# A two-layer transformer block on one core: the second attention with float32 probabilities and the value product in column tiles

**Profile.** The page is one execution under the profiler, slowest core; times in us unless marked ns, Lnnn a source line. Parts: engine busy times, 40 slices in busy tenths (PEclk is TensorE's granted clock), DMA queues, the critical chain, the costliest instruction groups (busy, mean ns, idle before and its releaser), DMA issues. The chain is left out here.

```text
span 1971.7 us, 80604 instructions
## 1 busy us (share of the span) xinstructions
PE 1641.8 (83%) x34082; PEld 1342.7 (68%) x34082; DVE 1537.5 (78%) x2818; ACT 1238.8 (63%) x2411; POOL 1257.4 (64%) x994
## 2 busy tenths in 40 slices
PE   1699999999865424989899998999989999948996
PEld 1466666666634213989899898998989989834553
DVE  7766666666678848899999999999899998554555
ACT  1355445544545423979789787887978878814444
POOL 0155555555556412887878887887878878816943
PEclk8799999999977667999999999999999999968998
DMA  3000000000000492011101111010111000040001
GB/s 101 1 2 1 0 0 0 0 0 0 0 1 1 148 315 61 9 31 31 30 8 28 31 31 31 21 30 18 28 30 32 20 18 12 4 135 1 1 1 43
DMA packets 119577, 61.99 MB, mean 31 GB/s; under 512 B 58720, under 2 KB 116576, under 8 KB 119296
## 3 DMA queue, kind: packets, MB, share of 16 engines
q1 hardware_dynamic: 118064, 55.28, 10.2%
q0 software_dynamic: 672, 2.10, 0.3%
q10 hardware_dynamic: 560, 0.26, 0.1%
HBM read 32.06 MB, written 25.56 MB: 29 GB/s over the span
## 5 line engine op out<-in xcount | busy, mean ns | idle before, releaser
L1213 POOL TENSOR_TENSOR PL<-PF,PH 128x512 f16<-128x512 f32 x512 | 659.7, 1306 | 194.5 <-ACT PF L1339 194.1
L1337 ACT ACTIVATE PH<-B 128x512 f16<-128x512 f32 x512 | 305.7, 597 | 115.3 <-PE B L1283 115.1
L1358 DVE TENSOR_TENSOR S1L<-A,S1H 128x512 f16<-128x512 f32 x512 | 331.2, 678 | 46.1 <-ACT S1H L1329 46.0
L1329 ACT CAST S1H<-A 128x512 f16<-128x512 f32 x512 | 302.2, 590 | 88.5 <-PE A L1259 87.9
L1278 PEld LDWEIGHTS B<-qd,toep_bwd 128*128 128x128 f16 x8192 | 280.5, 96 | 63.0 <-issue 3.3
L1283 PE MATMUL B<-idh,S1L 128*128 128x64 f16 x4096 | 310.6, 194 | 0.0
L1283 PE MATMUL B<-idh,S1H 128*128 128x64 f16 x4096 | 310.0, 193 | 0.0
L1339 ACT ACTIVATE PF<-B 128x512 f32<-128x512 f32 x512 | 303.0, 592 | 0.7
L1365 DVE TENSOR_REDUCE mq<-S1H 128x16 f32<-128x2048 f16 x128 | 290.7, 2271 | 0.0
L1278 PE MATMUL B<-qd,toep_bwd 128*128 128x32 f16 x8192 | 285.6, 177 | 0.0
L1253 PE MATMUL A<-kbd,qst 128*128 128x128 f16 x2048 | 203.6, 223 | 92.0 <-DVE kd L1422 36.2
(11 more groups left out here) (265 smaller groups left out, 4378.8 us busy)
## 6 DMA issues: line engine op xcount, KB each, us to landing
q_stack<-hs SPq DMA_DIRECT2D x16, 256.0 KB, 3.5
q_groups<-hx SPq DMA_DIRECT2D x16, 256.0 KB, 3.3
k_stack<-hs SPq DMA_DIRECT2D x16, 256.0 KB, 3.3
k_groups<-hx SPq DMA_DIRECT2D x16, 256.0 KB, 3.3
S<-k_groups SPq DMA_DIRECT2D x32, 128.0 KB, 2.6
qst<-q_stack SPq DMA_DIRECT2D x16, 256.0 KB, 3.4
kbd<-k_stack SPq DMA_DIRECT2D x64, 64.0 KB, 2.0
S<-q_groups SPq DMA_DIRECT2D x32, 128.0 KB, 2.9
```

The source lines that it names most:

```text
L1213: nc.gpsimd.tensor_tensor(PL[:, g, r, :, o], PF[:, j % NP32], PH[:, g, r, :, o], ALU.subtract).then_inc(pl_ok, 1)
L1329: nc.scalar.copy(S1H[:, t % 2, :, i * KC:(i + 1) * KC], A[i % NA][:, :].rearrange("p (h c) -> p h c", h=H1)).then_inc(s1_hi, 1)
L1337: nc.scalar.activation(PH[:, g, r, :, half * QC:(half + 1) * QC], bank, ACT.Exp, scale=SM1)
L1358: nc.vector.tensor_tensor(S1L[:, t % 2, :, o], A[i % NA][:, :].rearrange("p (h c) -> p h c", h=H1), S1H[:, t % 2, :, o], ALU.subtract).the ...
```

**Starting point.**

| what | us |
|---|---|
| time, median of 3 (lowest to highest) | 1981.16 (1972.22 to 1981.78) |
| profiled execution: span | 1971.7 |
| TensorE busy in the span | 1641.8 (83%) |
| VectorE | 1537.5 (78%) |
| ScalarE | 1238.8 (63%) |
| GpSimd | 1257.4 (64%) |
| second attention: first product of L1253 to last of L1299 | 748.7 to 1728.3 |
| exponential to float16, L1337, 512 times | 305.7, mean 0.597 |
| exponential to float32, L1339, 512 times | 303.0, mean 0.592 |
| low half on GpSimd, L1213, 512 times | 659.7, mean 1.306 |
| largest of the scores on VectorE, L1365, 128 times | 290.7, mean 2.271 |
| diagonal on VectorE, L1384, 64 times | 126.5, mean 1.977 |
| key spread on VectorE, L1422, 32 times | 101.4, mean 3.176 |

**Computes.**

```python
scores = jnp.einsum('bhqd,bhkd->bhqk', q, k)
dist_idx = pos_l - pos_r + M - 1             # M = 128; an index past the table's 255 rows is clamped
pos_emb = dist_emb[dist_idx]
rel_q = jnp.einsum('bhld,lrd->bhlr', q, pos_emb)
rel_k = jnp.einsum('bhrd,lrd->bhlr', k, pos_emb)
probs = softmax((scores + rel_q + rel_k) / sqrt(D))
ctx = jnp.einsum('bhqk,bhkd->bhqd', probs, v)
```

**Patch.** The exponential is taken once, to float32; the low half and its subtraction go. The value product is turned: a float32 stationary operand of 32 columns holds values and ones, the probabilities move, and four heads go to four column tiles of the array. The context comes out channel-first and is turned back by two float32 products per tile. The row bound becomes one row of rel_q's contraction: it is flattened by a small product and sent into that row by four transfers per tile. The last row of the distance table is subtracted from the tables and added to the bias of q and taken from that of k, so rel_k needs no product for far keys, and rel_q for far tiles is one product. The final scores lag nine slots instead of four, and key and query spreads go to GpSimd. The row maximum is taken pairwise.

```diff
+                nc.vector.tensor_tensor(bqk[:, 0:1], bqk[:, 0:1], dT[:, NDIST - 1:NDIST], ALU.add).then_inc(bias_ok, 1)
+                nc.vector.tensor_tensor(bqk[:, 1:2], bqk[:, 1:2], dT[:, NDIST - 1:NDIST], ALU.subtract).then_inc(bias_ok, 1)
...
+                nc.gpsimd.tensor_tensor(tf[:, :, :], tf[:, :, :], bc_last(far[:, :], TW), ALU.subtract).then_inc(sub_ok, 1)
...
-    LAG = 4
+    LAG = 9
+    FLAT = 3
+    SPREAD = 4
+    PV0 = LAG + 3
+    DONE = PV0 + SLOTS
...
+        def far_keys(t, r):
+            return t * P - (r + JG - 1) >= M_REL - 1
...
+                def shift(b, t):
+                    sp.wait_ge(mt_ok, tiles(b, t) + 1)
+                    for j in range(JG):
+                        sp.dma_start(qc[32 * j:32 * j + 1, :, t * 32:(t + 1) * 32],
+                                     mT[:, t % 2, j * 32:(j + 1) * 32]).then_inc(m_in, 16)
...
+                    pool.wait_ge(m_in, (tiles(b, t) + 1) * 16 * JG)
                     wait_for(pool, b_ready, slots(b, t - 1))
...
-                            nc.gpsimd.tensor_tensor(PL[:, g, r, :, o], PF[:, j % NP32], PH[:, g, r, :, o],
-                                                    ALU.subtract).then_inc(pl_ok, 1)
...
+                    near = [a for a in range(KC // JG) if not far_keys(t, i * KC + a * JG)]
...
-                    for a in range(KC // JG):
+                    for a in near:
...
+                def flatten(b, t):
+                    pe.wait_ge(mx_ok, tiles(b, t) + 1)
+                    wait_for(pe, c_ready, tiles(b, t) - 1)
+                    nc.tensor.matmul(O[t % 2][0:H1, 0:P], mx[:, :], ident[:, :].rearrange("p (a j) -> p j a", j=JG),
+                                     start=True, stop=True).then_inc(mt_ready, 1)
...
-                    nc.tensor.matmul(bank[:, :], ones_bf[:, :], dm[:, g, :, half * QC:(half + 1) * QC],
-                                     start=True, stop=False, skip_group_check=True)
...
+                    if t - r >= 2:
+                        nc.tensor.matmul(bank[:, :], bwd[:, 0:P], qd[:, t % 2, g * HG:(g + 1) * HG, half * QC:(half + 1) * QC],
+                                         start=True, stop=False, skip_group_check=True)
+                    else:
+                        for a in range(QC // JG):
...
+                def values(b, t, n):
+                    r, g, p = split(n)
+                    if p == 0:
+                        pe.wait_ge(p_ready, slots(b, t) + n + 2)
...
+                    for j in range(NQ):
+                        h = 2 * j + p
+                        mm = nc.tensor.matmul(O[t % 2][32 * j:32 * j + 32, g * P:(g + 1) * P],
+                                              VS[:, r, g * HG + h, :], PF[:, r % 2, g, h, :],
+                                              start=(n == 0), stop=(r == LT - 1 and p == 1),
+                                              skip_group_check=True, tile_position=(0, 32 * j))
...
+                def turn(b, t):
+                    pe.wait_ge(ot_ok, tiles(b, t) + 1)
+                    for g in range(NHG):
+                        mm = nc.tensor.matmul(O[t % 2][:, (NHG + g) * P:(NHG + g + 1) * P], OT[:, g * P:(g + 1) * P],
+                                              ident[:, :], start=False, stop=(g == NHG - 1), skip_group_check=True)
...
-                        nc.scalar.activation(PH[:, g, r, :, half * QC:(half + 1) * QC], bank, ACT.Exp, scale=SM1)
-                        wait_for(act, pl_ok, slots(b0, t0) + j + 1 - NP32)
-                        nc.scalar.activation(PF[:, j % NP32], bank, ACT.Exp, scale=SM1).then_inc(p_ready, 1)
...
+                        wait_for(act, pv_done, pvs(b0, t0) + (r - 2) * NHG + g + 1)
+                        nc.scalar.activation(PF[:, r % 2, g, :, half * QC:(half + 1) * QC], vb3(B[j % NB]), ACT.Exp,
+                                             scale=SM1).then_inc(p_ready, 1)
...
-                    nc.vector.tensor_reduce(mq[:, q, :], S1H[:, t % 2, :, q * P:(q + 1) * P], AX.X, ALU.max)\
+                def widest(b, t, k):
...
+                    nc.vector.tensor_tensor(mw[:, :, :], a, S1H[:, t % 2, :, k * PW:(k + 1) * PW], ALU.max)\
                         .then_inc(mx_step, 1)
```

More of the change, by code:

```diff
@@ L787, in l1_prepare @@
         hx = sb("hx", [P, 4, 2, 512], F16, st)
-        vf = sb("vf", [P, 2, 4, H1, D1], F32, st)
-        vo = sb("vo", [P, 2, 4, H1, DV], F16, st)
+        vf = sb("vf", [P, 2, 4, DIM], F32, st)
+        far = sb("far", [P, 2], F32, st)
         rb = sb("rb", [P, TILES, H1], F32, st)
@@ L802, in l1_prepare @@
         abs_ok, rp_ok, rb_ok, rb_out = (sem(n) for n in ("abs_ok", "rp_ok", "rb_ok", "rb_out"))
-        vp_ok, vf_ok, vh_ok, vo_ok, vones = (sem(n) for n in ("vp_ok", "vf_ok", "vh_ok", "vo_ok", "vones"))
+        vp_ok, vf_ok = sem("vp_ok"), sem("vf_ok")
+        bias_ok, far_ok, sub_ok = sem("bias_ok"), sem("far_ok"), sem("sub_ok")
         v_out = [sem("v_out0"), sem("v_out1")]
@@ L806, in l1_prepare, with grouped @@
         NCK = TOK // 512
-        def grouped(i, half):
-            return (hx[:, i, half].rearrange("p (j a) -> p j a", j=JG),
+        def grouped(n, half):
+            i, place = n % 4, half if n % 2 else 1 - half
+            return (hx[:, i, place].rearrange("p (j a) -> p j a", j=JG),
                     hs[:, i, half].rearrange("p (a j) -> p j a", j=JG))
@@ L1102, in back, with lagged @@
             return None if isinstance(b, int) and b == 0 else (b - 1, t - n + LT)
-        def behind(b, t, i):
-            at = back(b, t, 1 if i >= LAG else 2)
-            return at and (*at, (i - LAG) % SLOTS)
+        def lagged(b, t, i, lag):
+            for n in range(4):
+                k = i + n * SLOTS - lag
+                if 0 <= k < SLOTS:
+                    at = back(b, t, n)
+                    return (*at, k) if at and at[1] < LT else None
+            return None
         def split(j):
-            return j // UC, j % UC // 2, j % 2
+            return j // 4, j % 4 // 2, j % 2
@@ L1120, in slots, with pvs @@
         def slots(b, t):
             return b * (LT * SLOTS) + t * SLOTS
[L1123 to L1139, removed]
+        def pvs(b, t):
+            return b * (LT * LT * NHG) + t * (LT * NHG)
@@ L1141, in past, with spread_k, walk, run @@
         def past(t):
             return t >= LT
+        def far_keys(t, r):
+            return t * P - (r + JG - 1) >= M_REL - 1
+        def spread_k(eng, done, q):
+            eng.tensor_tensor(*spread(kd[:, :, q * P:(q + 1) * P], kc[:, :, q * P // JG:(q + 1) * P // JG]),
+                              ALU.mult).then_inc(done, 1)
+        def walk(step, n_past):
+            def run(eng):
+                for t in range(LT):
+                    for i in range(SLOTS):
+                        step(0, t, i)
+                with eng.Fori(1, BATCH) as b:
+                    for t in range(LT):
+                        for i in range(SLOTS):
+                            step(b, t, i)
+                for t in range(LT, LT + n_past):
+                    for i in range(SLOTS):
+                        step(BATCH - 1, t, i)
+            return run
@@ L1150, in _, with key_groups @@
                 qs = q_d.rearrange("(g f) e s (b t) -> b (f e s) g t", f=4, b=BATCH)
[L1151 to L1156, removed]
+                half = SEQ // 2
+                def key_groups(b):
+                    wait_for(sp, kd_ok, b * LT - 2)
                     for j in range(JG):
                         sp.dma_start(kc[32 * j:32 * j + 32], kg[b, j]).then_inc(kc_in, 16)
[L1160 to L1172, removed]
-                    for j in range(JG):
[L1174 to L1177, removed]
-                    sp.dma_start(rbb[:, :, :], rb_d.rearrange("(b t p) n -> b p t n", p=P, t=LT)[b]).then_inc(rb_in, 16)
-                    for g in range(NHG):
-                        wait_for(sp, o_ready, units(b - 1, LT - 1) + g + 1)
-                        sp.dma_start(vb[:, g], vs[b, g]).then_inc(v_in[g], 16)
@@ L1183, in _, with query_groups, queries @@
-                load(0)
-                with sp.Fori(1, BATCH) as b:
-                    load(b)
+                def query_groups(b):
+                    wait_for(sp, qd_ok, tiles(b, 0) * NHG)
+                    for j in range(JG):
+                        sp.dma_start(qc[32 * j + 1:32 * j + 32], qg[b, j, 1:32]).then_inc(qc_in, 16)
+                def queries(b, k):
+                    wait_for(sp, a_ready, slots(b - 1, 2 * k + 2))
+                    sp.dma_start(qst[:, :, k * half:(k + 1) * half],
+                                 qs[b, :, :, k * half:(k + 1) * half]).then_inc(qst_in[k], 16)
@@ new lines, in keys, with bounds @@
+                def keys(b, k):
+                    wait_for(sp, a_ready, slots(b - 1, LT - 1) + (k + 1) * SLOTS // 2)
+                    for f in range(4):
+                        sp.dma_start(kbd[32 * f:32 * f + 32, :, f, k * half:(k + 1) * half],
```

(211 more changed lines are left out.)

213 lines of the change are left out of this document (104 added, 109 removed).

**Forecast.** The prediction took TensorE alone to bound the second attention: slots of 1.52, 1.76 or 2.19 us, 512 times at clock 0.97, plus 35 us, against 980 now. Choosing between partial and full overlap, it forecast 1940 us, range 1830 to 2060.

**After the run.** The edit cost 2.4% of the run time.

The kernel after the change takes 2024.68 us (median of 4), the kernel before beside it 1977.97 us: 1.0242 times as long, 95% interval 1.0218 to 1.0266. It is slower by some 47 us.

The account below looks back on a forecast made before the run.

Parts of the forecast that it names:

- two cases: Float32 value products in the second attention: column tiles overlapping partly (chance 0.50) or fully (0.35); about 40 us gained.
- the three cases: Second attention's column tiles overlap fully, partly or not at all: stage 837, 964 or 1191 us, chances 0.35, 0.50, 0.15.
- the sum: TensorE's products per slot in the second attention added up: 1.52, 1.76 or 2.19 us, over 512 slots at clock 0.97.
- the path: Second attention: with evictions, subtraction, diagonal and key spread taken off the other engines, TensorE alone sets the pace.
- filling and draining: Second attention: an estimated 35 us added to the time of the 512 slots.
- the price of the values: Four float32 value products per slot in the second attention: 0.23, about 0.47 or 0.90 us, depending on column-tile overlap.
- partial overlap: Value products: each tile's two halves run in order, only neighbours overlap; about 0.47 us, slot 1.76, stage 964; chance 0.50.
- full overlap: Value products: all four column tiles overlap; 0.23 us, slot 1.52 us, stage 837 us; chance 0.35.
- The diagonal: TensorE's diagonal product in each slot of the second attention, 0.21 us, gone after the change.
- the far products: Second attention: rel_k loses 19% of its products (0.24 to 0.20 us); rel_q is one product in 3 of 16 slots (0.41 to 0.37).
- The strongest way to the other side: Value products: column tiles run one after another; stage 1191 us, kernel about 2190 us; chance 0.15.

**Why the prediction was wrong.**

Forecast were 1940 us, about 40 us gained; measured was a loss of some 47 us (1977.97 to 2024.68). The 40 us were a choice between two cases, not a mean: weighted with the chances stated for the three cases, the forecast stages gain some 26 us.

**The main cause was a transfer that the sum did not have.** The prediction summed TensorE's products and took the rest to be out of the way. The change leaves row 0 of each 32-row block of query groups to the row bound and loads the other 31. Such a load took 6.8 us to issue, four of them 21 us at 18 GB/s, and the bound's own transfers stood behind them in the same queue. The second tile of each of seven sequences took about 36 us instead of 29. With loads of 32 rows alone the kernel took 1979.25 us, 1.0034 times the kernel before instead of 1.0242: 2.1%, about 41 us, of the 47. With the 31 rows cut into 16 and 15 it took 1977.68 us, 1.0032 times. The step that failed is the path: that TensorE alone will set the pace once VectorE, ScalarE and GpSimd are relieved. They were relieved, but the change also put a chain of small transfers into every tile's path, and the prediction did not ask what stands ahead of them in the queue. The kernel's line of the load, `qg[b, j, 1:32]`, could have told it; the diff as printed ahead of the prediction doesn't show that line.

**The start was left out too.** An estimate of 35 us stood for filling and draining, with nothing for the preparation. The first product of the attention came 22.4 us later (748.7 to 771.1 us in the profiles): TensorE's last product ahead of it ended 11.0 us later, and the idle time between them grew from 36.2 to 47.6 us. Part of it was a new subtraction on VectorE beside a memset on GpSimd, part a wait for zeroed values that are needed only later. With the memset moved ahead and that wait left out the first product was at 752.9 us; the two were not tried one by one. Together with the 32-row loads the kernel took 1963.54 us, 0.9963 times the kernel before (0.9946 to 0.998).

**The stage came out as summed, in part by luck.** If the column tiles overlap in part, the prediction said, the stage takes 964 us: 929 of slots and 35 of filling and draining. With the 32-row loads it took 962 us (980 before), with TensorE busy for 922 and idle for 40. But the price of the values was right by luck. Forecast were 0.47 us a slot from a partial overlap; measured were 0.48 (0.45 by the forecast's count from start to start), and the tiles overlap fully. Four halves start within 0.02 us, the other four 0.13 us later, 0.22 us before the next slot's product. With the products of two slots put together the values took 0.70 us instead of 0.96 for two slots, so a slot's values stream for 0.22 us, about the 0.23 that the prediction gave to full overlap. The other 0.26 us is the way into the tiles and out, a term that the sum did not have. Partial overlap was to gain 16 us; the rest of the 40 counted on full overlap, with a stage of 837 us. Full overlap came, and the stage took 962. The Trainium skill (TensorE: Matmul & The Clock Gate, "Measured speedup vs the span model") has tiles in parallel a few ns apart, and the trace agrees (starts 6 to 7 ns apart). By its speedup of 3.07 for four row tiles, which column tiles nearly share, the values would have taken about 0.29 us (an estimate, from 0.90 for four whole products); they took 0.48.

**Where the expected gain went.** Per sequence the rebuilt attention, its loads mended, is hardly faster: 719.2 us for six sequences, 721.6 before. The diagonal (0.21 us a slot) and the far products are saved, and the values cost 0.24 us more (0.45 for 0.21, from start to start); TensorE is busy for 922 us of the stage, 921 before. The 18 us that the stage gains are in the first sequence (92.7 us for 113.3), about as much as the later start costs. Most of that is in its first tile, which took 27.7 us with VectorE busy throughout and now takes 13.4.

**The strongest way to the other side was the wrong one.** Column tiles one after another would have made about 2190 us; they overlapped, and the loss came by a transfer.

**What to carry to other kernels.**

When a change takes one row out of a block that is loaded, look at the number of rows in the new transfer before its bytes: load the full block and overwrite the row, or cut it into pieces of a row count that is fast (16 and 15 here). When a change sends data through the transfer queue within a loop, list what is issued ahead of it on that queue and how long that holds it. When products in column tiles stand between products of the whole array, put them together: here the way into the tiles and out cost 0.26 us, more than the 0.22 us that the products of a slot streamed.

**What the runs showed of the hardware.**

The number of rows decided the speed of a transfer. 32 rows of 16 pieces of 256 bytes were issued in 0.44 us (median), 16 rows in 0.32, 15 rows in 0.34, and 31 rows in 6.8 us, at 18 GB/s and 7.4% of the 16 engines' time. Shortest, median and longest issue in ns, of 31 rows and then of 32:

```profile
L1166 SPq DMA_DIRECT2D S<-q_groups x32: 257/6806/7267, 760.2 to 1653.2; - x32
L1166 SPq DMA_DIRECT2D S<-q_groups x32: 333/437/1952, 757.9 to 1598.3; - x32
```

The Trainium skill (DMA: Bandwidth & Descriptors, "Why a DMA increments its semaphore by 16 and not by 1") has the reason that fits: a transfer uses the largest number of engines up to 16 that divides the outermost count of both its sides, which makes 16 for 32, 16 for 16, 15 for 15 and one for 31. The times agree in all four; how many engines each transfer used no view shows.

A float32 product in column tiles is recorded as two halves, and the halves were interleaved: four first halves 6 to 7 ns apart, then 0.13 us after their start four second halves, not tile by tile. With two slots together there were four such groups, 0.13, 0.11 and 0.11 us apart. So the overlap was full where the forecast had neighbours alone.

VectorE's subtraction on 128x255 float32 elements took 7.00 us in the kernel after, until GpSimd's memset of another tile ended. Their timelines, VectorE and then GpSimd:

```profile
663.68 7.00 DVE L932 TENSOR_SCALAR dnear<-dT 128x255 f32<-128x255 f32 x1
```

```profile
663.61 6.92 POOL L866 MEMSET kbd<- 128x8192 f16 x1
```

With the memset moved ahead it took 0.34 us:

```profile
663.06 0.34 DVE L932 TENSOR_SCALAR dnear<-dT 128x255 f32<-128x255 f32 x1
```

The Trainium skill (SBUF — State Buffer, "Who interferes with whom") says that a tensor_scalar on VectorE can run in a mode that takes the port pair it shares with GpSimd, and that whichever of the two engines issues first keeps the pair for the whole instruction while the other waits. The rows agree: the memset began 0.07 us earlier, and the subtraction ended 0.15 us after it. Whether the subtraction ran in that mode no run shows.
